# Layer 3's source row by way of DRAM and a sorting ScalarE copy, with GpSimd's fourth elu subtraction behind VectorE's relative scores

**Trace summary.** How to read it: one execution, slowest core, us unless ns; L and a number is a source line. 1 busy time by engine, 2 the same in 40 slices (tenths; PEclk the granted TensorE clock), 3 DMA queues, 4 the chain that set the end, 5 groups by cost and what they waited for, 6 DMA issues and landing times.

```text
span 835.7 us, 16769 instructions
## 1 busy us (share of the span) xinstructions
PE 812.9 (97%) x6119; PEld 769.9 (92%) x6119; DVE 659.1 (79%) x1769; ACT 577.0 (69%) x1226; POOL 362.6 (43%) x373
## 2 busy tenths in 40 slices
PE   8898979999999999999999999999999999999997
PEld 8897969999999999999999999999999999999986
DVE  5857788796978879697887969788797978869664
ACT  3645758676877767677776778767677876765744
POOL 1642534436255443535444453544444454442420
PEclk9999999999999999999999999999999999999999
DMA  6221110311312031131213112111311312011001
GB/s 233 52 71 45 53 64 2 102 51 55 99 51 77 28 102 51 53 102 51 61 43 102 51 53 101 51 53 51 102 53 51 102 35 69 26 39 39 2 26 50
DMA packets 43920, 52.19 MB, mean 62 GB/s; under 512 B 10288, under 2 KB 27584, under 8 KB 43840
## 3 DMA queue, kind: packets, MB, share of 16 engines
q1 hardware_dynamic: 43840, 51.13, 18.8%
HBM read 42.61 MB, written 8.52 MB: 61 GB/s over the span
## 4 chain that ended last, share of the span: by engine, by line
PE 93%; DVE 4%; ACT 1%; issue 1%; DMA 0%; POOL 0%; DVEq 0%; ACTq 0%
PE sums L1253 41%; PE proj L1219 28%; PE sums L1292 12%; PE turn L1205 3%; PE turn L1270 3%; PE rows L1236 2%; PE turn L1339 2%; DVE prob L908 2%; PE rows L1228 1%; PE sums L1307 1%; DVE prob L952 0%; DMA x_in<-in_x 0%; DVE prob L962 0%; DVE elu L932 0%; DVE halves L836 0%
## 5 line engine op out<-in xcount | busy, mean ns | idle before, releaser
L1253 PE MATMUL sums<-y,prob 128*128 128x129 f32 x2048 | 243.3, 275 | 0.7 <-DVE prob L908 0.5
L1253 PEld LDWEIGHTS sums<-y,prob 128*128 128x128 f32 x2048 | 236.6, 192 | 2.6 <-DVE prob L908 1.1
L908 DVE SCALAR_TENSOR_TENSOR prob<-rows,r,mask 128x512 f32<-128x512 f32 x320 | 222.7, 744 | 8.7 <-PE rows L1236 8.7
L1219 PE MATMUL proj<-w,hT 128*128 128x264 f32 (+2 forms) x1152 | 153.8, 290 | 0.9 <-DVE w L780 0.6
L490 ACT COPY xl<-proj 128x258 f32<-128x258 f32 (+2 forms) x256 | 95.8, 375 | 77.6 <-PE proj L1219 75.8
L1219 PEld LDWEIGHTS proj<-w,hT 128*128 128x128 f32 x1152 | 144.6, 190 | 3.2 <-issue 1.2
L427 POOL TENSOR_TENSOR hT<-whole,hT 128x512 fp32r<-128x512 f32 x60 | 77.1, 1295 | 133.8 <-ACT hT L505 133.8
L427 POOL TENSOR_TENSOR h2T<-whole,h2T 128x512 fp32r<-128x512 f32 x64 | 89.6, 1400 | 98.0 <-ACT h2T L505 98.0
L1253 PE MATMUL sums<-xl,prob 128*128 128x257 f32 x512 | 119.1, 391 | 5.9 <-ACT xl L679 3.1
L1253 PEld LDWEIGHTS sums<-xl,prob 128*128 128x128 f32 x512 | 97.8, 194 | 23.8 <-issue 6.3
L1292 PE MATMUL sums<-xl,prob 128*128 128x256 f32 x480 | 110.5, 378 | 0.0
(11 more groups left out here) (109 smaller groups left out, 1067.1 us busy)
## 6 DMA issues: line engine op xcount, KB each, us to landing
adj_in<-in_adj SPq DMA_DIRECT2D x16, 1024.0 KB, 5.0
reach_row<-reach_dram SPq DMA_DIRECT2D x60, 256.0 KB, 3.7
x_in<-in_x SPq DMA_DIRECT2D x16, 512.0 KB, 3.7
out_x<-o SPq DMA_DIRECT2D x15, 512.0 KB, 3.0
prob<-in_L_gnn_W SPq DMA_DIRECT2D x1, 512.0 KB, 4.4
xl<-in_L_gnn_W SPq DMA_DIRECT2D x1, 512.0 KB, 7.5
out_x<-prob SPq DMA_DIRECT2D x2, 256.0 KB, 2.1
xl<-in_L_gnn_W SPq DMA_DIRECT2D x1, 256.0 KB, 7.6
```

The costliest lines, as they stand in the source:

```text
L908: nc.vector.scalar_tensor_tensor(out=into[:, c, :], in0=rows_b[k][:], scalar=sc.r[:, c, i:i + 1], in1=mask[b.slot][:, c, :], op0=ALU.max, ...
L1219: last = nc.tensor.matmul(proj_b[b][:, 0:n], parts[a][:, k, c * P:(c + 1) * P], w[v][k], start=(k == 0 and a == 0 and v == 0), stop=(k == ...
L1253: last = nc.tensor.matmul(sums_b[k][:, j * n:(j + 1) * n], weight[:, c, d * P:(d + 1) * P], y(c), start=(c == 0), stop=(c == NC - 1))
```

**Timings so far.**

| what | value |
|---|---|
| median of 3 runs | 839.04 us (836.92 to 840.61) |
| profiled execution, its own time | 837.82 us |
| profiled execution, span | 835.7 us |
| PE busy | 812.9 us, 97% of the span |
| DVE busy | 659.1 us, 79% |
| ACT busy | 577.0 us, 69% |
| POOL busy | 362.6 us, 43% |
| DMA, over the span | 52.19 MB, mean 62 GB/s |
| chain that ended last | PE 93%, DVE 4%, ACT 1%, issue 1% |

**Computes.**

```python
# layers 1 and 2
xl = (x @ W).reshape(B, N, H, F)
asrc = jnp.einsum('bnhf,hf->bnh', xl, a_src)
adst = jnp.einsum('bnhf,hf->bnh', xl, a_dst)
e = jax.nn.leaky_relu(asrc[:, :, None, :] + adst[:, None, :, :], NEG_SLOPE)
e = jnp.where(mask[..., None], e, NEG_INF)
attn = jax.nn.softmax(e, axis=1)
out = jnp.einsum('bsdh,bshf->bdhf', attn, xl)
...
# layer 3
Wh = jnp.matmul(h, W)
s_i = Wh @ a1
s_j = Wh @ a2
e = _leaky(s_i[:, :, None] + s_j[:, None, :])
e = jnp.where(adj > 0, e, jnp.float32(-9000000000000000.0))
attention = jax.nn.softmax(e, axis=1)
h_prime = jnp.einsum('bij,bjf->bif', attention, Wh)
return _leaky(h_prime)
```

**Modification.** Except in the last step, layer 3's row no longer goes through TensorE. SyncE stores the four relative scores of each partition to DRAM (`rel3_dram`), and loads them back, broadcast, into the part of `reach_row` that head 3 of layer 1 uses later in the step. ScalarE copies it, sorted, to `row3` in SBUF, then writes the copy scaled by 0.2 to the PSUM bank. VectorE reads the scaled one from PSUM and the plain one from SBUF. VectorE takes layer 2's peak ahead of the first masked weights of layer 3. GpSimd's fourth subtraction for the elu of layer 1 waits for VectorE's relative scores of layer 3 (`reach_made[2]`).

```diff
--- before.py
+++ after.py
@@ -127,6 +127,8 @@
 
 def by_act(s, name):
 
+    if name == "row3":
+        return not s.last
     return name in [f"q1_{h}" for h in range(HEADS) if s.t >= FROM_DRAM_SINCE[h]]
 
 
@@ -232,6 +234,7 @@
         row3 = sb("row3", [P, NODES])
         reach_row = sb("reach_row", [P, HEADS, NODES])
         reach_dram = nc.dram_tensor("reach_dram", (HEADS, P, NC), F32).ap()
+        rel3_dram = nc.dram_tensor("rel3_dram", (P, NC), F32).ap()
         low_col = sb("low_col", [P, NC])
         z3 = sb("z3", [P, NC])
         rz3 = sb("rz3", [P, NC])
@@ -294,6 +297,9 @@
         rows_full, rows_free = sem("rows_full"), sem("rows_free")
         rows_written = sem("rows_written")
         reach_stored = sem("reach_stored")
+        rel3_stored = sem("rel3_stored")
+        rel3_landed = sem("rel3_landed")
+        row3_made = sem("row3_made")
         row_landed = [sem(f"row_landed{h}") for h in range(HEADS)]
         prob_full = [sem(f"prob_full{i}") for i in range(3)]
         peak_made = [sem(f"peak_made{i}") for i in range(3)]
@@ -359,6 +365,16 @@
                 if s.front and s.after:
                     sp.wait_ge(mask_made, s.front.n + 1)
                     sp.dma_start(adj_in[:], adj_v[s.after.n]).then_inc(adj_loaded, 16)
+                if s.tail and not s.last:
+                    n = s.tail.n
+                    sp.wait_ge(reach_made[2], n + 1)
+                    sp.wait_ge(rel3_landed, n * 16)
+                    sp.dma_start(rel3_dram, sc3.rel[:, :, 0]).then_inc(rel3_stored, 16)
+                    sp.wait_ge(rel3_stored, n * 16 + 16)
+                    sp.wait_ge(rows_written, ROWS_ACT.before(s))
+                    sp.wait_ge(row_landed[HEADS - 1], (s.front or s.back).n * 16)
+                    sp.dma_start(reach_row[:, HEADS - 1, :], spread(rel3_dram.rearrange("(o p) c -> o (p c)", o=1))
+                                 ).then_inc(rel3_landed, 16)
                 if s.front:
                     n = s.front.n
                     sp.wait_ge(reach_made[0], n + 1)
@@ -368,6 +384,8 @@
                     sp.wait_ge(reach_stored, n * 16 + 16)
                     sp.wait_ge(rows_written, ROWS_ACT.before(s))
                     for h in range(HEADS):
+                        if h == HEADS - 1 and s.tail:
+                            sp.wait_ge(row3_made, s.tail.n + 1)
                         if by_act(s, f"q1_{h}"):
                             sp.dma_start(reach_row[:, h, :], spread(reach_dram[h:h + 1].rearrange("h p c -> h (p c)"))
                                          ).then_inc(row_landed[h], 16)
@@ -477,6 +495,8 @@
                 if s.front:
                     lesser(s, "elu1", 0, h2T, 1)
                     lesser(s, "elu2", 0, h2T, 2)
+                    if s.back:
+                        pool.wait_ge(reach_made[2], s.back.n + 1)
                     lesser(s, "elu3", 0, h2T, 3)
 
             steps(step)
@@ -579,8 +599,15 @@
             def low_row(s):
 
                 use, k = ROWS.use(s, "row3")
-                act.wait_ge(rows_full, ROWS_PE.use(s, "row3")[0] + 1)
-                nc.scalar.activation(row3[:], rows_b[k][:], ACT.Copy, scale=SLOPE).then_inc(low_row_made, 1)
+                if s.last:
+                    act.wait_ge(rows_full, ROWS_PE.use(s, "row3")[0] + 1)
+                    nc.scalar.activation(row3[:], rows_b[k][:], ACT.Copy, scale=SLOPE).then_inc(low_row_made, 1)
+                else:
+                    act.wait_ge(rel3_landed, s.tail.n * 16 + 16)
+                    nc.scalar.copy(by_chunk(row3[:]), by_node(reach_row[:, HEADS - 1, :])).then_inc(row3_made, 1)
+                    act.wait_ge(rows_free, use - 1)
+                    act.wait_ge(row3_made, s.tail.n + 1)
+                    nc.scalar.activation(rows_b[k][:], row3[:], ACT.Copy, scale=SLOPE).then_inc(rows_written, 1)
 
             def proj1(s, c):
                 for g in range(2):
@@ -892,6 +919,8 @@
             def scores3(s):
 
                 top(s, "3", sc3)
+                if not s.last:
+                    dve.wait_ge(rel3_stored, s.tail.n * 16)
                 nc.vector.tensor_scalar(sc3.rel[:], xl3[s.tail.slot][:, :, DIM:DIM + 1], sc3.top[:], None, ALU.subtract
                                         ).then_inc(reach_made[2], 1)
                 settle(nc.vector.tensor_scalar(low_col[:], xl3[s.tail.slot][:, :, DIM + 1], sc3.top[:], 0.0, ALU.add, ALU.max))
@@ -946,11 +975,16 @@
             def exponents3(s):
 
                 use, k = ROWS.use(s, "row3")
-                dve.wait_ge(low_row_made, s.tail.n + 1)
+                if s.last:
+                    dve.wait_ge(low_row_made, 1)
+                    low, row = row3[:], rows_b[k][:]
+                else:
+                    rows_ready(s, "row3")
+                    low, row = rows_b[k][:], row3[:]
                 for c in range(NC):
                     into = prob3[s.tail.slot][:, c, :]
-                    nc.vector.scalar_tensor_tensor(out=into, in0=row3[:], scalar=low_col[:, c:c + 1],
-                                                   in1=rows_b[k][:], op0=ALU.add, op1=ALU.max).then_inc(expo_made, 1)
+                    nc.vector.scalar_tensor_tensor(out=into, in0=low, scalar=low_col[:, c:c + 1],
+                                                   in1=row, op0=ALU.add, op1=ALU.max).then_inc(expo_made, 1)
                     if s.last and 1 <= c < 3:
                         weights3(s, c - 1)
                 nc.vector.engine_nop().then_inc(rows_free, 1)
@@ -1024,11 +1058,10 @@
                     head_weights(s, 0)
                 if s.tail:
                     exponents3(s)
+                if s.back:
+                    peak(s, "2", 1, xl2[:, :, DIM:DIM + 1], sc2)
                 if s.tail and not s.last:
                     weights3(s, 0)
-                if s.back:
-                    peak(s, "2", 1, xl2[:, :, DIM:DIM + 1], sc2)
-                if s.tail and not s.last:
                     weights3(s, 1)
                 if s.back:
                     scores2(s)
@@ -1342,7 +1375,7 @@
                         last.then_inc(turn_full, 1)
                 if s.front:
                     peaks(s, s.front, "1", 0, sc1)
-                if s.tail and s.t != 2:
+                if s.last:
                     spread_row(s, "row3", sc3.rel, reach_made[2], s.tail.n + 1)
                 if s.back:
                     if s.t == 1:
@@ -1359,8 +1392,6 @@
                     turn_w2()
                 if s.front and not by_act(s, "q1_0"):
                     spread_q1(s, 0)
-                if s.tail and s.t == 2:
-                    spread_row(s, "row3", sc3.rel, reach_made[2], s.tail.n + 1)
                 if s.t == 0:
                     turn_w3()
                 if s.back:
```

More of the change, by code:

```diff
@@ L1026, in step @@
                     exponents3(s)
-                if s.tail and not s.last:
-                    weights3(s, 0)
                 if s.back:
@@ L1031, in step @@
                 if s.tail and not s.last:
+                    weights3(s, 0)
                     weights3(s, 1)
```

**After the run.** The kernel needs nearly the same time, 0.29% more.

The changed kernel takes 840.97 us (median of 20 runs, 839.32 to 844.06); the kernel before takes 838.85 us beside it (20 runs, 836.92 to 841.11). The ratio of the two is 1.0029, with a 95% interval of 1.0019 to 1.0038: slower by 0.3%, some 2.4 us. The forecast was 845.0 us.

The account below looks back on a forecast made before the run. TensorE was taken to bound the kernel; its 0.44 us per step saved becomes waiting, and thirteen full steps lose 0.5 us each, 6.5 us, less savings in the first and last graphs: about +6 us, 845.0 us, between 832.0 and 851.0.

Parts of the forecast that it names:

- The saving of 0.44 us per step: On TensorE: dropping the four transposes of layer 3's row saves 0.44 us per step, 6.6 us over fifteen graphs.
- The delay of the row, 0.9 us: VectorE's exponents of layer 3 begin 0.9 us later: sorting copy 1.08 us, ScalarE there 0.2 us earlier, transfer landing in time.
- The place where the saving is lost: At head 0's output: VectorE's delay of about 0.5 us passes to TensorE, turning the 0.44 us saved into waiting.
- What VectorE takes back, 0.41 us: VectorE recovers 0.41 us at its wait for layer 2's peak row, then has no idle time until head 0's output.
- thirteen full steps at 0.5 us: Delay of VectorE passed to TensorE at head 0's output, 0.5 us in each of thirteen full steps: 6.5 us lost.
- The first and the last graphs: Steps outside the thirteen full ones: they save something, taken off the 6.5 us to leave about +6 us.
- GpSimd's order, priced at nothing: GpSimd's fourth subtraction moves behind the scores, which may get shorter; both seem to have slack before layer 2's projection: nothing.

**Why the prediction missed its size, and where it was right.**

The prediction said: TensorE saves 0.44 us per step; the row comes to VectorE 0.9 us later, by ScalarE's extra sorting pass; VectorE takes back 0.41 us of it; the remaining 0.5 us is passed to TensorE at head 0's output, so the saving turns into waiting there; about +6 us, 845 us. The kernel came out 2.4 us slower (840.97 against 838.85 us).

**What the outcome is made of.** The main cause of the missing gain is that each full step of the changed kernel is held by VectorE's chain from layer 3's exponents to head 0's output. The changed kernel's step is 49.20 us against 49.10 us, although TensorE has 0.44 us less to do. With VectorE's work ahead of that output cut by 1.06 us (half of head 0's masked weights left out) the changed kernel's step falls to 48.41 us and the kernel before's to 48.87 us: the saving is then there, 0.46 us per step, and the whole kernels stand at 830.24 against 835.81 us. The second cause is step 16, which has no layer 1 work: the row's way of 7.15 us lies open there. With that one step's row put back on TensorE the ratio to the kernel before falls from 1.0029 to 1.0014, some 1.3 us. So the 2.4 us come in about equal parts from the twelve full steps, 1.2 us in all, and from step 16.

**The saving of 0.44 us per step: right.** It is what the pair with the lighter VectorE showed.

**The delay of the row, 0.9 us: right, in part because two misses cancelled.** From layer 1's `top` to the exponents the delay measured 0.82 us. The transfer had landed when ScalarE came, as estimated. ScalarE came 0.39 us earlier, not 0.2 us (1.77 us behind layer 1's `top` against 2.16 us before), and the sorting copy with the gap behind it took 1.22 us for the 1.08 us assumed.

**The place where the saving is lost: right.** TensorE waits 0.31 us per step for head 0's output, 13 times, where only its weight loads had waited 0.18 us. A pause of 0.2 us inside the 32 matmuls just ahead of it, which take 3.94 us in place of 3.73, was not foreseen; with VectorE's work cut it is gone too.

**What VectorE takes back, 0.41 us: the step that failed.** Between layer 3's exponents and head 0's output VectorE took back 0.75 us of its 0.82 us delay, so that TensorE got this output 0.07 us late and not 0.5 us late. The prediction counted only the wait for layer 2's peak row. It left out the 0.12 us that VectorE waited ahead of layer 2's peak itself, and the 0.2 us by which the instructions follow each other closer without these waits. So the term "thirteen full steps at 0.5 us" was really 0.10 us a step, 1.3 us for thirteen in place of 6.5 us. A delay must be followed through every gap of the chain down to where it is handed over, not through the largest gap alone.

**The first and the last graphs: the last ones wrong in sign.** The prediction let both save something, without a row for either. The first step with the new way saved 0.1 us (50.94 to 50.80 us). The last ones cost: the time from the last graph's mask to the end grew by 1.7 us (102.3 to 104.0 us), of which 1.2 us went when step 16's row was made by TensorE again. This cost, which the prediction did not have, makes up about half of the 2.4 us; without it the outcome would have been further from the forecast, so part of the agreement is luck.

**GpSimd's order, priced at nothing: right.** Without GpSimd's wait for the scores the changed kernel took 840.77 us, 1.0026 of the kernel before. The scores of VectorE do get shorter beside it, 0.23 us in place of 1.17 us, but the transfer that they start is not late in a full step either way.

**The order of layer 2's peak, now ahead of layer 3's first masked weights: not priced.** In the changed kernel it is neutral in full steps (49.20 us with it, 49.16 us with the old order) and saves 1.5 us in step 2 (50.80 against 52.27 us; the whole kernel took 843.09 us with the old order). On the kernel before it costs 0.36 us per step: with the row left on TensorE and only this order and GpSimd's wait changed, the kernel took 843.61 us, as VectorE idles 1.06 us for the projection ahead of the peak. With a row that comes sooner (the copy left unsorted, 837.87 us) the same wait returns at 0.28 us and keeps part of the gain. The unsorted copy with the old order of the peak wasn't tried, so how much of the 0.44 us an earlier row would give back stays open.

**What to carry to other kernels.**

In this kernel, taking work from the engine that is 97% busy paid only once no other engine's chain ended at the same moment: look at the place in a step where the busiest engine's waits are small but not zero (here 0.18 us on the weight loads) and count how much earlier the other engine could arrive before taking anything away. To test it, lighten that other engine on both kernels and compare the two; the pair prices the saving cleanly. And a longer way through memory that is hidden in a full step must be checked in the steps at the end of the pipeline, where its cover is missing.

**What the runs showed of the hardware.**

The same ScalarE copy of 512 values per partition takes 1.12 us when it reads every fourth value (16 bytes apart) and 0.62 us when it reads them in a row. The Trainium skill, in "SBUF — State Buffer", section "Door 1: The DMA port swizzle", says that memory is read in lines of 16 bytes and that each access which crosses into a new line is charged; the two durations agree with that, as every read of the sorting copy is in another line.

A VectorE operation on 4 values per partition took 1.16 us when GpSimd's subtraction had started 0.14 us before it, and 0.23 us with GpSimd idle; it ended when the subtraction did (447.08 against 447.06 us). Putting GpSimd behind it only moved the 1.21 us to a later one of the small operations. The Trainium skill, in "SBUF — State Buffer", section "SBUF: two separate sides", describes a port pair that GpSimd shares with some of VectorE's operations, `tensor_scalar` in its two-port modes among them, and that whichever starts first holds for its whole instruction; these rows agree.

A row of the profile without idle time is no proof that an engine sets the pace: TensorE showed no idle time of its matmuls at head 0's output in the kernel before, and yet a lighter VectorE shortened its full step by 0.23 us. A merged row can hide a wait as well: the changed kernel's 32 matmuls are printed as one row without idle time, and only their 3.94 us against 3.73 us show the pause.
